# Three VectorE operations rewritten with a second tensor operand

## The edit

Three operations of VectorE that read one tensor and scalars are written with two tensors. The copy of x into its rounded part becomes the maximum of x with itself. The mean of squares takes its epsilon from a small tensor that is filled once at the start. The normalisation multiplies by the reciprocal broadcast along the row as a tensor, in place of a scalar for each partition. The values, the order of the instructions and the semaphores are as before, but for the one fill at the start.

```diff
+        eps = sb("eps", [P, REP])
...
-                    V.tensor_copy(x_hi[:, :, :], x_raw[:, :, :]).then_inc(sm["x_hi_ready"], 1)
+                    V.tensor_tensor(x_hi[:, :, :], x_raw[:, :, :], x_raw[:, :, :], ALU.max).then_inc(sm["x_hi_ready"], 1)
...
-                V.tensor_scalar(meansq[:, k, 0:n], sumsq[:, k, 0:n], 1.0 / D, EPS, ALU.mult, ALU.add
-                                ).then_inc(sm["ms_ready"], 1)
+                V.scalar_tensor_tensor(meansq[:, k, 0:n], sumsq[:, k, 0:n], 1.0 / D, eps[:, 0:n], ALU.mult, ALU.add
+                                       ).then_inc(sm["ms_ready"], 1)
...
-                V.tensor_scalar(probs[:, p % 2, 0:KEYS], probs[:, p % 2, 0:KEYS], rden[:, p:p + 1], None, ALU.mult
+                V.tensor_tensor(probs[:, p % 2, 0:KEYS], probs[:, p % 2, 0:KEYS], rden[:, p:p + 1].to_broadcast([P, KEYS]), ALU.mult
                                 ).then_inc(sm["probs_ready"], 1)
...
+            setup(V.memset(eps[:, :], EPS))
```

## What the kernel has to compute

```python
def _rmsnorm(t, w):
    var = jnp.mean(t * t, axis=-1, keepdims=True)
    return t * jax.lax.rsqrt(var + EPS) * w
...
q = jnp.einsum('bsd,ed->bse', x, Wq).reshape(bsz, seqlen, HQ, D)
...
q = _rope(_rmsnorm(q, q_norm_w), pos)
k = _rope(_rmsnorm(k, k_norm_w), pos)
...
scores = jnp.einsum('bqhd,bkhd->bhqk', q, k_all) * SCALE
scores = jnp.where(valid[:, None, None, :], scores, -1e+30)
probs = jax.nn.softmax(scores, axis=-1)
o = jnp.einsum('bhqk,bkhd->bqhd', probs, v_all)
o = o.reshape(bsz, seqlen, HQ * D)
return jnp.einsum('bse,de->bsd', o, Wo)
```

## Where the time went without the edit

| what | value |
|---|---|
| median of 3 runs (lowest, highest) | 1356.71 us (1356.4, 1359.16) |
| the profiled execution: its own time, its span | 1358.99 us, 1357.2 us |
| TensorE matmul busy (granted clock 0.995 of full) | 1286.2 us, 95% |
| VectorE busy | 878.8 us, 65%, 2235 instructions |
| ScalarE busy | 878.0 us, 65% |
| GpSimd busy | 926.2 us, 68% |

### Profiler output for the unedited kernel

The page is one execution under the profiler, slowest core; times in us unless marked ns, Lnnn a source line. Parts: engine busy times, 40 slices in busy tenths (PEclk is TensorE's granted clock), DMA queues, the critical chain, the costliest instruction groups (busy, mean ns, idle before and its releaser), DMA issues. The chain is left out here.

```text
span 1357.2 us, 29237 instructions
## 1 busy us (share of the span) xinstructions
PE 1286.2 (95%) x8896; PEld 1165.0 (86%) x8896; DVE 878.8 (65%) x2235; ACT 878.0 (65%) x2412; POOL 926.2 (68%) x1131
## 2 busy tenths in 40 slices
PE   4899999999899999999999999999899999999999
PEld 3789999988789988998888898999788899899887
DVE  6766666666676666666766667666667666666644
ACT  5666667666576666666666666666666666666740
POOL 7677777776767777777667777777677777777600
PEclk9899999999999999999999999999999999999999
DMA  6654444555554545454656444455565445454511
GB/s 221 222 177 147 136 133 141 154 156 166 177 167 150 153 137 158 137 147 148 196 165 183 138 141 131 140 148 166 176 181 175 135 145 158 137 156 133 164 49 62
DMA packets 73250, 207.09 MB, mean 153 GB/s; under 512 B 12176, under 2 KB 12464, under 8 KB 73008
## 3 DMA queue, kind: packets, MB, share of 16 engines
q0 software_dynamic: 40960, 134.25, 33.9%
q1 hardware_dynamic: 31392, 69.53, 15.7%
q10 hardware_dynamic: 816, 2.29, 0.5%
HBM read 195.77 MB, written 12.36 MB: 153 GB/s over the span
## 5 line engine op out<-in xcount | busy, mean ns | idle before, releaser
L1121 POOL DMA_INDIRECT kv_rows<-in_kv,step_idx x512 | 514.0, 1004 | 169.4 <-issue 141.0
L688 ACT ACTIVATE soft<-soft,min_all 128x544 f32<-128x544 f32 x256 | 191.5, 748 | 200.0 <-DVE min_all L882 200.0
L462 PEld LDWEIGHTS O<-pT,kv_rows 128*128 128x128 f32 x2048 | 260.6, 191 | 21.4 <-ACT pT L675 5.6
L462 PE MATMUL O<-pT,kv_rows 128*128 128x128 f32 x2048 | 271.2, 276 | 5.2 <-ACT pT L675 3.8
L882 DVE CUSTOM_DVE_ANT_0 soft<-SX,mask 128x544 f32<-128x544 f32 x256 | 184.6, 721 | 127.3 <-PE SX L181 127.2
L181 PE MATMUL SX<-kT,qT_hi 128*128 128x288 f32 (+1 forms) x1024 | 222.1, 306 | 2.4 <-DVE qT_lo L916 2.4
L675 ACT ACTIVATE pT<-PT 128x640 f32<-128x640 f32 x256 | 179.7, 702 | 40.2 <-PE PT L451 40.2
L898 DVE TENSOR_TENSOR oT_lo<-O,oT_hi 128x128 fp32r<-128x128 f32 x256 | 73.9, 289 | 186.3 <-ACT oT_hi L682 186.3
L902 DVE TENSOR_TENSOR kT<-KT,kT 128x512 fp32r<-128x512 f32 x256 | 175.6, 686 | 8.6 <-ACT kT L647 7.1
L181 PE MATMUL PROJ<-w_hi,x_hi 128*128 128x512 f32 x384 | 154.6, 403 | 24.7 <-DVE w_lo L822 16.7
L1141 POOL TENSOR_TENSOR rstd<-meansq,minus_half 128x4 f32<-128x4 f32 (+1 forms) x96 | 103.3, 1077 | 104.5 <-DVE meansq L870 103.4
(11 more groups left out here) (206 smaller groups left out, 2475.6 us busy)
## 6 DMA issues: line engine op xcount, KB each, us to landing
mask<-mask_rows SPq DMA_DIRECT2D x64, 272.0 KB, 4.1
stage<-in_wqkv SPq DMA_DIRECT2D x22, 512.0 KB, 3.7
x_raw<-in_xT SPq DMA_DIRECT2D x32, 256.0 KB, 2.7
kv_rows<-in_kv,step_idx POOLq DMA_INDIRECT x512, 3.5
stage<-in_wo SPq DMA_DIRECT2D x16, 512.0 KB, 4.2
y_tile<-y_running SPq DMA_DIRECT2D x32, 256.0 KB, 2.8
y_running<-y_tile SPq DMA_DIRECT2D x31, 256.0 KB, 2.0
out<-kv_rows SPq DMA_DIRECT2D x8, 256.0 KB, 2.0
```

The costliest lines, as they stand in the source:

```text
L462: nc.tensor.matmul(O[:, 0:P], kv_rows[:, b, c, GK * D + h * D:GK * D + (h + 1) * D], pT[:, c * P:(c + 1) * P], start=c == 0, stop=False)
L688: nc.scalar.activation(probs[:, p % 2, 0:KEYS], scores[:, p % 2, :], ACT.Exp, bias=min_all[:, p:p + 1], scale=-1.0, accum_out=den[:, p:p + ...
L1121: G.indirect_dma_start(kv_rows[:, b, c, :], None, kv[:, :], bass.IndirectOffsetOnAxis(ap=step_idx[:, b * LC + c:b * LC + c + 1], axis=0)). ...
```

## Timing with the edit

The edit cost 1.1% of the run time.

| | before | after |
|---|---|---|
| median of 6 runs each (lowest, highest) | 1357.40 us (1356.01, 1359.16) | 1371.73 us (1370.62, 1375.12) |
| ratio after to before, 95% interval | | 1.0108 (1.0094 to 1.0123) |
| span of the profiled execution, granted clock | 1357.2 us, 0.995 | 1372.7 us, 0.993 |

The changed kernel is 1.08% slower, 14.3 us by the medians. The first part of the page of the kernel after gives the busy time of each engine, its share of the span, and the number of instructions.

The account below looks back on a forecast made before the run. TensorE was taken to bound the kernel. Waits for x_lo 0.8, for oT_lo 2 and new waits 1, less 2 for earlier gathers, made about 2 us more: 1358.5 us, between 1353.5 and 1364.

Parts of the forecast that it names:

- TensorE bounds the kernel, and only what reaches one of its waits counts: Whole kernel: TensorE's matmuls are busy 95% of the span, VectorE 65%; longer VectorE work counts only where TensorE waits.
- The normalisation goes from 558 to about 735 ns, 45 us in all: VectorE's normalisation of 544 columns, scaled from a 697 ns two-tensor operation: 0.18 us more each, 45 us over 256.
- The copy of x goes from 444 to 697 ns: VectorE's copy of x on two tensors: from 444 to 697 ns, 8 us more over 31 copies.
- The mean of squares saves 3 us: VectorE's mean of squares, 246 ns for four columns: a second operand may save some, counted as 3 us less.
- Hardly any of it lies on the path: Of VectorE's about 50 us gain, TensorE's waits take 0.8 us for x_lo, 2 for oT_lo, 1 at rotation pairs.
- Fewer one-tensor operations let GpSimd's gathers come sooner, 2 us back: GpSimd's gathers may come sooner with fewer one-tensor operations: 2 us back of TensorE's 11.7 us wait for gathered rows.
- The strongest way to a slower end: Rotating pairs in 32 tiles: 0.18 us reaches TensorE at one or two pairs per tile, about 1365 us; slower: chance 0.35.

## Afterwards

### Why the prediction was wrong

The forecast was 1358.5 us, in effect no change; the kernel became 14.3 us slower, 1.08%. The main cause is that the normalisation on two tensors holds VectorE about 0.22 us longer for each of the 256 pairs, and that VectorE has no slack behind it at two to five of the eight pairs of the tiles at a group's edges (0, 6 and 7 of 8) and at about one of every other tile. There TensorE's step from pair to pair grew by 0.21 to 0.28 us in most cases, and by 0.11 us in the middle tiles. With the normalisation changed alone the kernel took 1371.65 us against 1358.28, 13.4 us of the whole. With the same two-tensor form on 332 of the 544 columns and the others left unnormalised, so that it lasted about as long as the old one, it took 1359.11 us, no measurable change. With the old form and a small operation in front of it, which pushes what follows back by 0.14 us, it took 1368.59 us, 10.3 us more.

- *TensorE bounds the kernel, and only what reaches one of its waits counts.* This holds: the end moved by 14.3 us for 66.4 us of added VectorE work.
- *The normalisation goes from 558 to about 735 ns, 45 us in all.* It went to 792 ns on average, 60 us in all. Undisturbed it went from 504 to 726 ns (the medians); the estimate was set against the old mean, which held disturbed ones already, and 697 ns scaled by the columns would have been 741, not 735. The operation needs about 0.22 us more and not 0.18. The Trainium skill, VectorE: DVE Perf Modes, section "The perf-mode tier table (the rule you actually need)", has float32 operations on one SBUF tensor at twice the rate of those on two, and the trace agrees in direction, with the copy of x from 444 to 699 ns on 512 columns.
- *The copy of x goes from 444 to 697 ns.* It went to 699 ns, and its three exposed waits grew by 0.8 us, as forecast. With the copy and the mean of squares changed alone the kernel was 2.6 us slower.
- *The mean of squares saves 3 us.* Together with the new normalisation it cost 4.3 us more on VectorE, 313 ns against 246. The form isn't the cause: with the copy and the mean of squares changed and the normalisation left, it took 241 ns, 0.3 us less in all, and with the normalisation alone changed the old form took 282. So the forecast 3 us weren't there, and the growth came with the longer normalisation.
- *Hardly any of it lies on the path; under 4 us come in, at the waits for x's rest and for the output's rest (2 us) and at new waits of that kind (1 us).* This is the step that failed: 14.3 us came in. It took TensorE's listed waits, 12 of 0.18 us, as the number of places where a delay could enter. That nobody waits for the normalised probabilities is true, before and after, 0.3 us. But VectorE works in a fixed order, and what matters is who waits for the operations behind it: the minimum of the masked scores, the keys' rest, the output's rest. The prediction held that the minimum mostly waits for its scores anyway. It did so at 132 of the 256 pairs; at the other 124 the growth passed on to the operations behind. The list of waits shows badly where it then met TensorE: the waits for the output's rest at the output projection rose from 3.4 to 6.4 us and those for the keys' rest from 2.7 to 5.6, but the whole list gained 4 us while the span gained 15.5.
- *Fewer one-tensor operations let GpSimd's gathers come sooner, 2 us back.* TensorE's wait for gathered rows did fall, from 11.7 to 5.4 us, but not for that reason. GpSimd got no faster: its busy time rose from 926 to 951 us, and its gathers' issue from 1004 to 1030 ns each. TensorE came to those rows later, and so waited less.
- *The strongest way to a slower end: a rotating pair in each of the 32 tiles, through minimum, exponential and output, about 1365 us.* This was nearer, since the delay does pass on through the minimum, but the way and the places were off. Where the steps grew, TensorE mostly waited for the keys' rest and other rests that VectorE takes behind the minimum; and the count was one or two pairs in every tile alike. Measured by the form placed in some tiles alone, the edge tiles lose 0.95 us each (11.4 us for 12) and the middle tiles 0.23 us each (4.6 us for 20).

The two parts, 13.4 us for the normalisation alone and 2.6 us for the other two, add to 16.0 against 14.3 measured together, and the split of the normalisation by tiles, 11.4 and 4.6 us, to 16.0 as well, against 13.4 for it whole; the intervals of these runs are about 2 us wide to either side, so no more is to be read from that.

### What to carry to other kernels

On an engine with a fixed order of work, the cost of a longer operation isn't told by who waits for its result. Look at what stands behind it in the order: if the next operation starts at once, with no wait of its own, the growth passes on to it and to whoever waits for it. Count such places one by one in the tiles where the engine has its extra work, as its busy share over the whole (65% here) and TensorE's listed waits both hide them; the steps between starts, and the idle time in front of weight loads, show them.

### What the runs showed of the hardware

The two-tensor form is also held up more by GpSimd. Worked out from the records: the 11 normalisations that started while GpSimd scaled the rotated queries took 1126 ns on average before and 1438 ns after, and those that started during a table product with the sines 613 and 901 ns, while undisturbed ones took 504 and 726. So the first kind of collision adds 622 ns to the old form and 712 to the new, the second 109 and 175. The Trainium skill, SBUF — State Buffer, section "Who interferes with whom", says that a VectorE instruction with two SBUF inputs contends with a GpSimd instruction that reads SBUF; the trace agrees, with 901 against 726 ns. GpSimd paid too. Its table products before and after:

```profile
L1136 POOL TENSOR_TENSOR table<-sin,norm_w 128x64 f32<-128x64 f32 x124 | 55.4, 446 | 0.0
```

```profile
L1138 POOL TENSOR_TENSOR table<-sin,norm_w 128x64 f32<-128x64 f32 x124 | 63.4, 511 | 0.0
```

The gathers paid with the length as well. Worked out from the records, issues that overlapped a normalisation took 1064 ns on average before and 1194 with the normalisation alone on two tensors, and the others 983 and 984 ns.

These collisions aren't needed for the loss. With the two-tensor form on 332 columns the disturbed normalisations took 1187 and 673 ns as against 505 undisturbed, so VectorE met much the same collisions, and the kernel was not measurably slower; GpSimd, with 924.8 us busy, wasn't slowed. With the old form and the small operation in front GpSimd was busy for 922.6 us, no more than the 926.2 of before, and the kernel was still 10.3 us slower. Whether a slowed GpSimd adds a little in the changed kernel isn't shown.
